# An earlier transposition of the row maxima, an earlier load of group 1's shift rows, and another split of the last tile

### What is the reference?

```
x: 4 x 512 x 1024 f32; 32 query heads, 8 key/value heads of 32; 8 experts, rank 16
q, k, v = rope(split(layernorm(x) @ w_qkv.T + b_qkv))         # rope on q and k only
a   = softmax(causal(q @ k.T / sqrt(32))) @ v                 # 4 query heads share one k, v
x1  = x  + layernorm(a @ w_o.T + b_o)
n   = layernorm(x1)
g   = softmax over the 2 largest of (n @ gate_w.T), 0 elsewhere
lo  = sum_e g[e] * ((n @ lora_A[e].T) @ lora_B[e].T)
out = x1 + layernorm(n @ base_w.T + base_b + 2 * lo)
```

### What does the change do?

T moves between V1 and V2 in each step, and in step 30 ahead of D. VectorE takes the low part of the shift rows one unit of maxima sooner; ScalarE takes the high part ahead of the copy of the values. The shift rows of group 1 are loaded ahead of the last two value stores. In the tile before the last, the addition that frees block 0 is put between the two halves of the low part of the transposed input. For the last tile the blocks are 392, 512 and 256 columns wide, the first three chunks of block 2 come ahead of the low-rank product, the statistics have three parts, and one half of the output takes its scale and residual on VectorE and its bias on ScalarE.

```diff
--- before.py
+++ after.py
@@ -30,6 +30,8 @@
 FFN_COLS = [(0, AGW + 256), (AGW + 256, 384), (AGW + 640, 384)]
+LAST_COLS = [(0, AGW + 256), (AGW + 256, 512), (AGW + 768, 256)]
+LAST_STATS = [(0, 512), (512, 256), (768, 256)]
@@ -59,9 +61,9 @@
-ORDER = ("S0 R0 R1 S1 S2 V0 V1 V2 V3 R2 T R3 R4 "
+ORDER = ("S0 R0 R1 S1 S2 V0 V1 T V2 V3 R2 R3 R4 "
          "S3 S4 S5 R5 D S6 R6 R7 S7 R8 S8 S9 R9 R10").split()
-ORDER_OUT = [("S0 S1 S2 V0 V1 V2 V3 S3 S4 S5 D T S6 S7 O0 S8 O1 S9 O2 "
+ORDER_OUT = [("S0 S1 S2 V0 V1 V2 V3 S3 S4 S5 T D S6 S7 O0 S8 O1 S9 O2 "
@@ -126,9 +128,9 @@
-def final_cols(t):
-    return [slice(0, HALF), slice(HALF, D)] if t == NT - 1 else [slice(0, D)]
+def ffn_cols(t):
+    return LAST_COLS if t == NT - 1 else FFN_COLS
@@ -168,6 +170,7 @@
         ln_st = [m(f"ln_st{j}", [P, 2, 6]) for j in range(LN)]
+        ln_last = m("ln_last", [P, len(LAST_STATS), 6])
@@ -534,6 +537,8 @@
                 for t in range(TT * b, TT * b + TT):
+                    if t == NT - 2:
+                        load_shift(1)
@@ -581,7 +586,7 @@
             for n in range(NG):
-                if n + 1 < NG:
+                if 0 < n < NG - 1:
@@ -639,9 +644,14 @@
             def store_out(t):
-                for i, cols in enumerate(final_cols(t)):
-                    sp.wait_ge(z_step, 9 * t + 9 + i)
-                    sp.dma_start(out[t][:, cols], z[:, cols]).then_inc(out_stored, 16)
+                sp.wait_ge(z_step, 9 * t + 9)
+                sp.dma_start(out[t], z[:]).then_inc(out_stored, 16)
+            def store_last(t):
+                sp.wait_ge(z_step, 9 * t + 11)
+                sp.dma_start(out[t][:, HALF:D], z[:, HALF:D]).then_inc(out_stored, 16)
+                sp.wait_ge(z_norm, t + 2)
+                sp.dma_start(out[t][:, 0:HALF], z[:, 0:HALF]).then_inc(out_stored, 16)
@@ -650,7 +660,10 @@
                 if t > 0:
-                    store_out(t - 1)
+                    if t < NT:
+                        store_out(t - 1)
+                    else:
+                        store_last(t - 1)
@@ -748,7 +761,7 @@
             def scale_z(t):
-                pool.wait_ge(z_step, 9 * t + 8)
+                pool.wait_ge(z_step, 9 * t + (9 if t == NT - 1 else 8))
@@ -879,19 +892,19 @@
                     split_att(0)
+                if 0 < n < NG - 2:
+                    shift_to_hi(n + 1)
                     copy_values(n - 1)
-                if 0 < n < NG - 2:
-                    shift_to_hi(n + 1)
...
                 exps(n, 5)
+                if n == NG - 2:
+                    shift_to_hi(n + 1)
                     copy_sums(n - 1)
-                    if n == NG - 2:
-                        shift_to_hi(n + 1)
@@ -925,9 +938,14 @@
                 act.wait_ge(z_scale, 2 * t + 2)
-                for cols in final_cols(t):
-                    nc.scalar.activation(z[:, cols], z[:, cols], ACT.Identity, bias=ln_nm[1][:],
-                                         scale=ln_rs[1][:]).then_inc(z_norm, 1)
+                nc.scalar.activation(z[:], z[:], ACT.Identity, bias=ln_nm[1][:], scale=ln_rs[1][:]).then_inc(z_norm, 1)
+            def normalise_last(t):
+                act.wait_ge(z_scale, 2 * t + 2)
+                nc.scalar.activation(z[:, HALF:D], z[:, HALF:D], ACT.Identity, bias=ln_nm[1][:], scale=ln_rs[1][:]
+                                     ).then_inc(z_norm, 1)
+                act.wait_ge(z_step, 9 * t + 10)
+                nc.scalar.activation(z[:, 0:HALF], z[:, 0:HALF], ACT.Identity, bias=ln_nm[1][:]).then_inc(z_norm, 1)
@@ -935,10 +953,10 @@
             split_ffn(3)
+            normalise_x1(0)
             split_ffn(4)
-            normalise_x1(0)
+            transposed2(0)
             copy_sums(NG - 1)
-            transposed2(0)
@@ -950,7 +968,10 @@
                         low_to_sbuf(t - 1)
-                    normalise_z(t - 1)
+                    if t < NT:
+                        normalise_z(t - 1)
+                    else:
+                        normalise_last(t - 1)
@@ -968,10 +989,10 @@
-            def moments(j, count, before_it):
+            def moments(j, count, before_it, parts=None):
                 dve.wait_ge(count, before_it + 2)
-                nc.vector.bn_aggr(ln_mv[j][:], ln_st[j][:]).then_inc(count, 1)
+                nc.vector.bn_aggr(ln_mv[j][:], ln_st[j][:] if parts is None else parts).then_inc(count, 1)
@@ -1086,7 +1107,7 @@
                                 maxima(n, j)
-                            if (kind, n, j) == ("R", 1, 3):
+                            if (kind, n, j) == ("R", 1, 2):
@@ -1133,8 +1154,8 @@
-            def lo2(t):
-                for h in range(2):
+            def lo2(t, halves=(0, 1)):
+                for h in halves:
@@ -1183,32 +1204,57 @@
-            def ffn_sum(t):
+            def ffn_add(t, b):
+                if b == 0:
+                    wait(dve, out_stored, 16 * t)
+                at, w = ffn_cols(t)[b]
+                lo = max(at, AGW)
+                dve.wait_ge(lora_ps, 3 * t + b + 1)
+                cols = slice(lo - AGW, at + w - AGW)
+                nc.vector.tensor_tensor(z[:, cols], bank[4 + b][:, lo - at:w], bf_row[:, cols], ALU.add
+                                        ).then_inc(z_step, 1)
+            def ffn_sum(t, first=0):
+                for b in range(first, 3):
+                    ffn_add(t, b)
+                dve.wait_ge(z_step, 9 * t + 3)
+                statistics(z, 1, z_step, 9 * t + 3)
+            def last_part(i):
+                at, w = LAST_STATS[i]
+                nc.vector.bn_stats(ln_last[:, i, :], z[:, at:at + w]).then_inc(z_step, 1)
+            def last_sum(t):
                 s = 9 * t
-                wait(dve, out_stored, 16 * t)
-                for b, (at, w) in enumerate(FFN_COLS):
-                    lo = max(at, AGW)
-                    if t == NT - 1 and b == 2:
-                        dve.wait_ge(z_step, s + 2)
-                        nc.vector.bn_stats(ln_st[1][:, 0, :], z[:, 0:HALF]).then_inc(z_step, 1)
-                    dve.wait_ge(lora_ps, 3 * t + b + 1)
-                    cols = slice(lo - AGW, at + w - AGW)
-                    nc.vector.tensor_tensor(z[:, cols], bank[4 + b][:, lo - at:w], bf_row[:, cols], ALU.add
-                                            ).then_inc(z_step, 1)
-                if t == NT - 1:
-                    dve.wait_ge(z_step, s + 4)
-                    nc.vector.bn_stats(ln_st[1][:, 1, :], z[:, HALF:D]).then_inc(z_step, 1)
-                    moments(1, z_step, s + 3)
-                else:
-                    dve.wait_ge(z_step, s + 3)
-                    statistics(z, 1, z_step, s + 3)
+                ffn_add(t, 0)
+                ffn_add(t, 1)
+                dve.wait_ge(z_step, s + 2)
+                last_part(0)
+                last_part(1)
+                ffn_add(t, 2)
+                dve.wait_ge(z_step, s + 5)
+                last_part(2)
+                moments(1, z_step, s + 4, ln_last[:])
...
-                for i, cols in enumerate(final_cols(t)):
-                    dve.wait_ge(z_norm, t + 1 + i)
-                    nc.vector.tensor_tensor(z[:, cols], z[:, cols], x1[t % X1][:, cols], ALU.add).then_inc(z_step, 1)
+                dve.wait_ge(z_norm, t + 1)
+                nc.vector.tensor_tensor(z[:], z[:], x1[t % X1][:], ALU.add).then_inc(z_step, 1)
+            def last_residual(t):
+                dve.wait_ge(z_scale, 2 * t + 1)
+                low_half, high_half = slice(0, HALF), slice(HALF, D)
+                nc.vector.scalar_tensor_tensor(out=z[:, low_half], in0=z[:, low_half], scalar=ln_rs[1][:],
+                                               in1=x1[t % X1][:, low_half], op0=ALU.mult, op1=ALU.add
+                                               ).then_inc(z_step, 1)
+                dve.wait_ge(z_norm, t + 1)
+                nc.vector.tensor_tensor(z[:, high_half], z[:, high_half], x1[t % X1][:, high_half], ALU.add
+                                        ).then_inc(z_step, 1)
@@ -1233,11 +1279,13 @@
                 if n > 0:
-                    maxima_of(0, 1, 2)
+                    maxima_of(0, 1)
...
                     shift_lo(n + 1)
+                if n > 0:
+                    maxima_of(2)
@@ -1272,11 +1320,17 @@
                     low_lo(t - 1)
-                if 1 <= t < NT:
+                    lo2(t, (0,))
+                    ffn_add(t - 1, 0)
+                    lo2(t, (1,))
+                    ffn_sum(t - 1, 1)
+                elif t == NT:
+                    low_lo(t - 1)
+                    last_sum(t - 1)
+                    last_residual(t - 1)
+                elif t > 0:
                     lo2(t)
-                if t > 0:
-                    if t != NT - 1:
-                        low_lo(t - 1)
+                    low_lo(t - 1)
@@ -1288,7 +1342,7 @@
                     scale_att(2)
-                if t > 0:
+                if 0 < t < NT:
@@ -1550,7 +1604,6 @@
                     pe.wait_ge(row_max, NR * NG)
```

(22 more changed lines are left out.)

### Where does the old version spend its time?

How to read it: one execution, slowest core, us unless ns; L and a number is a source line. 1 busy time by engine, 2 the same in 40 slices (tenths; PEclk the granted TensorE clock), 3 DMA queues, 4 the chain that set the end, 5 groups by cost and what they waited for, 6 DMA issues and landing times.

```text
span 1017.4 us, 17424 instructions
## 1 busy us (share of the span) xinstructions
PE 993.5 (98%) x6408; PEld 816.2 (80%) x6408; DVE 662.9 (65%) x1954; ACT 400.4 (39%) x682; POOL 450.7 (44%) x489
## 2 busy tenths in 40 slices
PE   6999999999999999999999999999999999999996
PEld 5889888898885666666666669999999999999996
DVE  6753443334557889988999867666666666666654
ACT  6431321210126877777777662222222222222211
POOL 1443542432437999999998820111111111111110
PEclk9999999999999999999999999999999999999999
DMA  9342342228237786755555373222222222222101
GB/s 355 128 166 83 125 145 103 84 104 207 83 143 194 183 216 185 188 158 146 148 141 153 117 233 105 86 83 83 83 83 83 83 83 82 83 79 76 55 22 41
DMA packets 78644, 127.23 MB, mean 125 GB/s; under 512 B 7776, under 2 KB 46944, under 8 KB 75488
## 3 DMA queue, kind: packets, MB, share of 16 engines
q1 hardware_dynamic: 78560, 126.13, 41.0%
HBM read 85.20 MB, written 40.37 MB: 123 GB/s over the span
## 4 chain that ended last, share of the span: by engine, by line
PE 93%; DMA 3%; ACT 1%; DVE 1%; POOL 1%; SPq 0%; issue 0%; POOLq 0%
PE bank L1312 21%; PE bank L1314 21%; PE bank L1313 21%; PE bank L1384 8%; PE bank L1422 7%; PE bank L1406 7%; PE bank L1321 2%; DMA q_t<-shift_l 1%; PE bank L1443 1%; PE bank L1583 1%; PE bank L1449 1%; DMA wf_raw<-w_ffn 1%; PE bank L1452 1%; ACT prob L850 0%; PE bank L1478 0%
## 5 line engine op out<-in xcount | busy, mean ns | idle before, releaser
L1033 DVE CUSTOM_DVE_ANT_0 bank<-bank,row_mask 128x384 f32<-128x384 f32 (+3 forms) x512 | 236.1, 519 | 53.4 <-PE bank L1384 53.2
L662 POOL TENSOR_TENSOR ln_rs<-ln_ve,minus_half 128x1 f32<-128x1 f32 x64 | 59.8, 934 | 395.9 <-DVE ln_mm L977 395.9
L850 ACT ACTIVATE prob<-bank 128x512 f32<-128x512 f32 x320 | 173.6, 599 | 35.2 <-PE bank L1406 29.0
L1312 PE MATMUL bank<-wf_h,xt_h 128*128 128x384 f32 (+1 forms) x384 | 129.7, 338 | 0.9 <-DVE z L1197 0.9
L1314 PE MATMUL bank<-wf_l,xt_h 128*128 128x384 f32 (+1 forms) x384 | 130.1, 339 | 0.0
L1313 PE MATMUL bank<-wf_h,xt_l 128*128 128x384 f32 (+1 forms) x384 | 129.6, 338 | 0.0
L1384 PE MATMUL bank<-k_t,q_t 96*128 96x384 f32 (+3 forms) x512 | 123.1, 337 | 0.0
L1312 PE MATMUL bank<-xt_h,wq_h 128*128 128x512 f32 x304 | 119.8, 394 | 0.0
L1314 PE MATMUL bank<-xt_l,wq_h 128*128 128x512 f32 x304 | 118.6, 390 | 0.0
L1313 PE MATMUL bank<-xt_h,wq_l 128*128 128x512 f32 x304 | 118.5, 390 | 0.0
L720 POOL TENSOR_TENSOR key_sum<-key_sum,prob 128x512 f32<-128x512 f32 x92 | 116.6, 1292 | 0.0
(11 more groups left out here) (118 smaller groups left out, 1904.3 us busy)
## 6 DMA issues: line engine op xcount, KB each, us to landing
q_t<-q_scratch SPq DMA_DIRECT2D x32, 512.0 KB, 5.3
q_scratch<-turn_h SPq DMA_DIRECT2D x16, 512.0 KB, 2.7
q_scratch<-turn SPq DMA_DIRECT2D x16, 512.0 KB, 2.9
q_t<-q_scratch SPq DMA_DIRECT2D x32, 256.0 KB, 5.6
att_scratch<-att SPq DMA_DIRECT2D x32, 256.0 KB, 2.5
at_raw<-att_scratch SPq DMA_DIRECT2D x16, 512.0 KB, 3.8
x<-x SPq DMA_DIRECT2D x16, 512.0 KB, 4.2
out<-z SPq DMA_DIRECT2D x15, 512.0 KB, 2.9
```

Source lines behind the costliest of these rows:

```text
L662: nc.gpsimd.tensor_tensor(ln_rs[j][:], ln_ve[j][:], minus_half[:], ALU.pow).then_inc(count, 1)
L850: nc.scalar.activation(prob[n % 2][:, i, :, :].rearrange("p h q -> p (h q)"), score_bank(n, i)[:], ACT.Exp, scale=INV_SQRT_HD).then_inc(pr ...
L1033: last = nc.vector.tensor_tensor_reduce(out=row, in0=row, in1=row_mask[:, SEQ - w:SEQ], scale=1.0, scalar=LOWEST, op0=ALU.add, op1=ALU.max ...
L1312: mm(dst, a_h, w_h, start=start, stop=False, skip_group_check=True)
```

### How fast was the old version?

| what | before |
|---|---|
| median of 3 runs | 1020.37 us (1019.03 to 1021.51) |
| profiled execution | 1019.11 us, its span 1017.4 us, granted TensorE clock 0.997 |
| TensorE products / weight loads busy | 993.5 us (98%) / 816.2 us (80%) |
| VectorE / ScalarE / GpSimd busy | 662.9 us (65%) / 400.4 us (39%) / 450.7 us (44%) |
| chain that ended last | TensorE 93%, DMA 3%, ScalarE, VectorE and GpSimd 1% each |

### Did it help?

New time over old: 0.9951, so close to no change.

| what | before | after |
|---|---|---|
| median of 5 runs | 1019.54 us (1018.86 to 1021.51) | 1014.87 us (1014.30 to 1015.31) |
| ratio | | 0.9951, 95% interval 0.9936 to 0.9965 |
| profiled execution, its span | 1019.11 us, 1017.4 us | 1014.98 us, 1013.3 us |
| TensorE products / weight loads busy | 993.5 / 816.2 us | 993.2 / 810.3 us |

The change makes the kernel 0.5% faster. The forecast was 1016.0 us with a range of 1012.5 to 1020.5.

The account below looks back on a forecast made before the run. TensorE, busy 98% of the span, was taken to bound all three changed stretches. Gains of 7.3 us less 3 us for the seam give 4.3 us, so 1020.4 becomes about 1016.0 us, between 1012.5 and 1020.5.

Parts of the forecast that it names:

- the longest wait: Start of attention: TensorE waits for group 1's shift rows, queued behind the last value stores; sent earlier, 2.3 us back.
- The seam: Each of 30 steps: T cuts the 32-column value products; the full-array product behind takes 0.50, not 0.40 us; 3 us lost.
- The short waits: Attention: nine late weight loads for shift rows, 4.1 us in all; T about 0.7 us earlier gives 3 us back.
- The joints and the end: Last tile: 0.4 us before its first block, 0.7 us before the low-rank product, 0.4 us statistics, 0.2 us shared halves.
- Step 30 and tile 0: Attention's step 30 and tile 0 of stage 3: together about 0.3 us gained.
- The strongest way to the other side: Seam drains both ways, 0.25 us a step, 7.5 us; only 4.3 us come back: 1023.6 us; slower had 0.08.

### Why was the prediction right, though two of its terms were not?

The forecast of 1016.0 us held: the kernel takes 1014.87 us. It was a sum of 7.3 us gained and 3 us lost. Two of its terms were too small, in opposite directions, and cancelled; that the number came so close is in part luck.

- **The main cause of the gain is the earlier load of group 1's shift rows.** Group 1 is the second group of attention. That part alone takes the kernel from 1020.79 to 1015.78 us (ratio 0.9955), as much as the whole change (0.9951). The forecast gave it 2.3 us, the length of the longest wait. This is the step that failed: it priced the wait and not what the wait does to the clock. Behind it the granted clock is 0.50 from 309 to 311 us, the value products of that step take 3.63 us instead of 2.36 us, and the step from group 1 to group 2 takes 10.68 us instead of 8.97 us, 1.7 us more. The mean clock of 0.997 and the page's slices of 25 us hide it; windows of 2 us show it. In the profile with the earlier load alone both are gone, and the two steps from group 0 to group 2 take 17.04 us instead of 21.20 us. The other executions agree: over the 55 of kernels with the late load the granted clock of the whole span is 0.9955 in the mean, over the 30 of kernels with the earlier load 0.9975. On a span of 1018 us that is an estimate of 2.0 us, on top of the 2.3 us wait. The 0.997 of the kernel before belongs to one execution with a better clock than most. The Trainium skill, "TensorE: Matmul & The Clock Gate", section "What's actually happening", says that the array's clock is gated by how busy the engine has been recently, and that it is idle at 1.2 GHz and busy at 2.4 GHz. By that rule, the trace agrees: 0.50 after the wait of 2.30 us, 1.00 where the wait is gone.
- **The seam was named, and priced at a third.** The forecast said that T inside the 32-column value products costs 0.1 us a step, 3 us in all, from the 0.50 us of a product behind such a stretch against 0.40 us. T is the transposition of the row maxima. Measured with T behind the last value product, the steady step is 8.79 us, with T inside 9.13 us, with T and a product of row scores inside at two places 9.46 us: 0.34 and 0.33 us for a cut. The forecast took one side of it, and both sides cost: the value products take 2.44 us in two pieces against 2.30 us in one, and T holds the product behind it for 0.20 us instead of 0.03 us. Against the kernel before, whose step is 8.97 us, the net is 0.16 us a step, 4.5 us in 28 steps. The other 0.18 us are what the step loses between 8.97 and 8.79 us when T leaves its old place between the row scores and the order of VectorE and the banks change with it; the forecast had no term for that, and how it divides between them is not shown. The Trainium skill, "TensorEngine Tiling (Array Packing)", section "Key Properties", says that a change of the tiling mode drains the engine. By that rule a cut costs whatever product makes it, and the trace agrees: 0.34 us with T and 0.33 us with row scores.
- **The short waits** were counted at 3 us of 4.1. With T inside the values and nothing else of the change but the orders that belong to it, the 28 steps lie 0.3 us over their steady length, before 2.6 us: about 2 us come back. In the profile of the whole change this is not seen (2.6 us), since one transfer of shift rows took 5.7 us and held step 10 for 1.5 us. That step is held by 0.5 to 1.5 us in six of the eight profiles, with T early or not. The four kernels with T at its old place lie 2.3 to 5.3 us over, the three with it inside the values 0.3 to 2.6 us. How much of it a typical run has stays open. T also moved up more than the 0.7 us of the forecast: it passes a unit of row scores too, and starts 1.65 us instead of 2.64 us behind the first value product.
- **The joints and the end** were put at 1.7 us (0.4 and 0.7 at the joints, 0.4 and 0.2 at the end) and are 2.1 us: the last stretch goes from 26.37 to 24.27 us, and to 24.28 us with that part alone. Step 30 and tile 0 were put at 0.3 us; step 30 alone gives 0.97 us (13.54 to 12.57 us). Tile 0 gives 0.4 us in the two profiles (21.97 to 21.56 us from group 31 to its transposition), and the tiles behind it take 0.3 us more. But the profile of the kernel before is a short one there: in the four other kernels with the old order of tile 0 this stretch takes 22.59 to 23.66 us, and TensorE waits 0.9 to 2.0 us for `y` from ScalarE; in the three with the new order it takes 21.54 to 21.56 us, without that wait. So tile 0 is worth 0.4 to 2.1 us.
- **The strongest way to the other side**, a drain of the array before and behind T of 0.25 us a step, was near the truth as a mechanism, at 0.34 us. It did not decide the time, because 0.18 us a step come back elsewhere in the step and because the start gave about twice what was counted.

The same change with T behind the last value product takes 1009.51 us (ratio 0.9889). It has no cut; some short waits for shift rows are back (11 at the weight loads, 4.1 us), and it is still 5.4 us under the change by the medians, 6.3 us by the ratios.

### What carries over to other kernels?

A wait of TensorE that is long against the products around it is to be priced with the granted clock behind it: look at the windows of the few microseconds after it. Keep products that use 32-column tiles in one stretch, and put a small full-array product behind it, where it delayed the next product by 0.03 us here, not inside. One profile is one execution: before a wait or a clock is priced from it, compare its mean clock and its length with those of the other executions. When a forecast is a sum of gains and losses, measure one part at a time: a right total says little of its terms.

### What did the runs show of the hardware?

A wait of TensorE for 2.30 us, at the start of attention, was followed by about 3.4 us at half the clock (worked out from the granted clocks of 0.82, 0.50 and 0.83 in three windows of 2 us). With a wait of 2.62 us it was about 6.8 us (0.86 in 3 us, then 0.50 in 6 us). All three profiles with such a wait have the half clock behind it, and none of the five without it has it there. The kernel with the wait of 2.62 us differs from the one with 2.30 us, the kernel before, only in its last two tiles, some 680 us later, and yet the two profiles differ by 1.9 us there (21.20 and 23.13 us from group 0 to group 2). What sets the length of this tail stays open.

The transposition of the maxima, a full-array product, costs 0.34 us inside the 32-column products. At their end the next product starts 0.03 us behind it. Between two other full-array products the stretch around it is 0.09 us longer (3.09 against 3.00 us from the first value product to the fourth scores).
